# Weighing the values of an attention for four key tiles at a time in place of two, with eight probability buffers in place of four

## The chip, the cores and the metric

The kernel runs on the 8 cores of one Trainium2 chip. The cores exchange nothing: each computes its own part of the output from the same program. The metric is the device time of the slowest core, in microseconds (us).

## The reference, cut to what matters

The input is `x` of shape (2, 2048, 256). The reference adds a layer norm of an attention block to it, then a layer norm of a two-layer local-attention and feed-forward block. The change lies in the first attention, which has 16 heads of 16 channels and no mask:

```python
h = layernorm(x) + positional_encoding
q, k, v = (h @ W + b).reshape(b, s, 16, 16)        # for Wq, Wk, Wv
scores = einsum('bshd,bthd->bhst', q, k) / sqrt(16)
attn = softmax(scores, axis=-1)
out = einsum('bhst,bthd->bshd', attn, v).reshape(b, s, 256) @ Wo + bo
```

Everything after it (norms, two layers of local attention over windows of 128, gated feed-forward) is left alone by the change.

## The kernel before, in words

Four cores share a sequence. Each core computes keys and values of all 2048 tokens (16 key tiles of 128), and queries for 730 columns (`OWN`), its own tokens and the reach of the later layers. `attention` (from L87) does this in two stages: groups of 4 tiles are normalised, projected and split into three bfloat16 parts that go through a DRAM scratch, and then the 16 heads are done one after the other. `layers` follows when all of `attention` is done.

The stage of the heads has one hand-written order of work on each engine; the engines meet only in semaphores. For a head `n`:

- **Maxima.** `max_step` (L613, matmul L626) multiplies a query tile by 512 keys into one of the three PSUM banks of `ring`; DVE's `reduce` (L454, L457) takes the row maximum. A head has 24 such steps (`MSTEPS`). They run ahead: in pairs 0 to 2 of head n the last nine of head n+1, in pairs 3 to 7 the first fifteen of head n+2. After the last one `row_max` (L459) negates the maxima, TensorE turns them (`turn_max`, L630, in pair 4), DVE splits them into bfloat16 rows (`take_maxima`, L465), and a DMA puts these beside the queries, so that the scores come out with the maximum taken off.
- **Scores.** `scores(n, k)` (L654, matmul L663) makes the scores of one key tile for all 730 columns, two matmuls into one of the two buffers of `ps_s` (`S_BUFS`). ScalarE takes the exponential into one of `P_BUFS` buffers `probs` (L557), in storage that is free by then (`x_in`, `pe_in`).
- **Weighing.** `weigh` (L667, matmul L678) multiplies a key tile's probabilities by the values (32 columns a head: 16 channels, a column of ones for the sum, padding), float32, into four groups of 32 partitions of one PSUM bank `ps_o`: even key tiles into groups 0 and 1, odd ones into 2 and 3, the halves of the 730 columns apart. All of a head is summed in `ps_o`. Each float32 matmul appears as two instructions in the trace.
- **Sums.** When a head is weighed, ScalarE copies `ps_o` out (`take_sums`, L544), TensorE adds the groups and turns the result (`turn_sums`, L634, matmul L639) into a bank of the ring, and DVE divides by the sums (`normalise`, L472).

Everything that lands in the ring is a "use": use i takes bank i mod 3, and TensorE waits until DVE is done with use i-3 before it:

```python
if i >= RING:
    ten.wait_ge(ring_left, i - RING + 1)
```

TensorE's order is the loop at L689: for each head 8 pairs of key tiles, in pair p the scores of tile 2p+2, a use, the scores of tile 2p+3, a use, `weigh` of the tiles 2p and 2p+1, and the uses that are left (in pair 0 they all come ahead of `weigh`). A pair has three maxima; pair 4 has the turn ahead of them, pair 1 the sums of the head before behind them (`uses_in`, L213). Head 14 has no maxima from pair 3 on, and head 15 has none.

The other waits that meet the change: ScalarE's exponential of step k waits for the weighing of tile k-4 (`weighed`), TensorE's scores of step k for the exponential k-2, `weigh` for the exponentials of its tiles and, in a head's first call, for `sums_out`.

Of the kernel before, what the change touches and what calls it, by code (L numbers as in the profile page):

```python
# [24 lines left out]
TILES = S // P  # L25
CH = D // P
# [10 lines left out]
OWN = LATER_OUT + DEPTH * LAYER_REACH  # L37
# [49 lines left out]
def attention(nc, x, pe, wq, bq, wk, bk, wv, bv, bo, ident_d, pick_d, q_scratch, k_scratch, hidden, v_pad, ident,  # L87
# [7 lines left out]
    with ExitStack() as ctx:  # L95
        def sb(name, shape, dt=F32):
            return ctx.enter_context(nc.sbuf_tensor(name, shape, dt))

        def sem(name):
            return nc.alloc_semaphore(name=name)  # L100

        def sbs(name, shape, dt=F32):
            return [sb(f"{name}{n}", shape, dt) for n in range(2)]
# [13 lines left out]
        def planes(kind):  # L117
            return slice(kind * CH, (kind + 1) * CH)

        x_in, pe_in, h_grp = sbs("x_in", [P, G, D]), sbs("pe_in", [P, G, D]), sbs("h_grp", [P, G, D])  # L120
        h_t = sbs("h_t", [P, CH, GT])
        qk = sbs("qk", [P, 2 * CH, GT])
# [31 lines left out]
        def kinds_with(g):  # L154

            return [(kinds(g).index(kind) + 1, kind) for kind in kinds(g)]
# [5 lines left out]
        def all_stored(eng, g):  # L162
            if g >= 0:
                eng.wait_ge(stored[g % 2], 16 * sum(stores(u) for u in range(g % 2, g + 1, 2)))

        N_W, N_CONST = 16 * 3, 16 * 6
        U_BUFS, P_BUFS = 4, 4
        MCOLS = 512
        M_OF_TILE = S // MCOLS
        MSTEPS = Q_TILES * M_OF_TILE  # L170
        PAIRS = TILES // 2
        M_PER = MSTEPS // PAIRS
        LATE_PAIRS = 3
        M_EARLY = MSTEPS - LATE_PAIRS * M_PER
        S_COLS = OWN // 2
        TURN_PAIR, TURN_AT = LATE_PAIRS + 1, 0
        HALF_SLOTS = Q_TILES // 2
        halves = [(0, S_COLS), (S_COLS, OWN)]
        O_COLS = HALF_SLOTS * P
        assert OWN % 2 == 0 and M_PER * PAIRS == MSTEPS  # L180


        assert U_BUFS == 4 and P_BUFS == 4
        spare = [p[:].rearrange("p r n t -> p (r n t)") for p in part]
        k_stack = [sb(f"k_stack{u}", [P, S], BF16)[:] for u in range(2)] + [b[:, 0:S] for b in spare]
        q_stack = ([sb(f"q_stack{u}", [P, Q_TILES * P], BF16)[:] for u in range(2)]
                   + [b[:, S:S + Q_TILES * P] for b in spare])
        probs = [b[:].rearrange("p g d -> p (g d)")[:, 0:OWN] for b in (*x_in, *pe_in)]
        sums = h_grp[0][:].rearrange("p g d -> p (g d)")[:, 0:O_COLS]
        pick = sb("pick", [P, 2 * V_COLS])  # L190
        max_part = sb("max_part", [P, Q_TILES, M_OF_TILE])
# [15 lines left out]
        s_ready, exp_done, weighed, sums_out = sem("s_ready"), sem("exp_done"), sem("weighed"), sem("sums_out")  # L207
# [5 lines left out]
        def uses_in(n, pair):  # L213
            if pair < LATE_PAIRS:
                steps = [("max", n + 1, M_EARLY + pair * M_PER + i) for i in range(M_PER)]
            else:
                steps = [("max", n + 2, (pair - LATE_PAIRS) * M_PER + i) for i in range(M_PER)]
            steps = [s for s in steps if s[1] < H1]
            if pair == 1 and n > 0:
                steps.append(("sums", n - 1))  # L220
            if pair == TURN_PAIR and n + 1 < H1:
                steps.insert(TURN_AT, ("turn", n + 1))
            return steps
# [284 lines left out]
        @block.scalar  # L508
        def _(act):
            def copy_ht(g):  # L510
                ht_ps.wait(act, g)
                for c in range(CH):
                    nc.scalar.copy(h_t[g % 2][:, c], bank[g % 2][c][:]).then_inc(ht_sb.sem, 1)

            def take_part(g, i, kind, r):
                b, of = g % 2, planes(kind)
                if r == 0:
                    qk_out.wait(act, g, i * CH)
                    all_stored(act, g - 2)
                else:  # L520
                    rest_ready.wait(act, g, i)
                nc.scalar.copy(part[b][:, r, of], qk[b][:, of]).then_inc((part0, part1)[r].sem, 1)  # L522


            act.dma_start(ident[:], ident_d).then_inc(ident_loaded, 16)
            for n, w in enumerate((wq, wk, wv)):
                act.dma_start(w_sb[:, n], w.rearrange("(c p) n -> p c n", p=P)).then_inc(w_loaded, 16)
            for n, bias in enumerate((bq, bk)):
                for c in range(CH):
                    act.dma_start(b_col[:, n, c:c + 1],  # L530
                                  bias[c * P:(c + 1) * P].rearrange("(p o) -> p o", o=1)).then_inc(consts, 16)
            for row, bias in ((bv_row, bv), (bo_row, bo)):
                act.dma_start(row[:], bias.rearrange("(o n) -> o n", o=1).broadcast_to([P, D])).then_inc(consts, 16)
            copy_ht(0)
            for g in range(GROUPS):
                for i, kind in kinds_with(g):
                    take_part(g, i, kind, 0)
                if g + 1 < GROUPS:
                    copy_ht(g + 1)
                for i, kind in kinds_with(g):  # L540
                    take_part(g, i, kind, 1)


            def take_sums(n):  # L544
                act.wait_ge(weighed, (n + 1) * PAIRS)
                if n > 0:

                    act.wait_ge(ring_filled, use_at["sums", n - 1] + 1)
                nc.scalar.copy(sums, ps_o[:, 0:O_COLS]).then_inc(sums_out, 1)

            act.wait_ge(cleared, 2)
            for step in range(H1 * TILES):
                act.wait_ge(s_ready, step + 1)
                if step >= P_BUFS:

                    act.wait_ge(weighed, (step - P_BUFS) // 2 + 1)
                nc.scalar.activation(probs[step % P_BUFS].rearrange("p (m c) -> p m c", m=2),  # L557
                                     ps_s[step % S_BUFS][:, :, 0:S_COLS], ACT.Exp).then_inc(exp_done, 1)
                if step >= TILES and step % TILES == 1:
                    take_sums(step // TILES - 1)  # L560
            take_sums(H1 - 1)

        @block.tensor
        def _(ten):
# [65 lines left out]
            def turn_max(n, i):  # L630
                ten.wait_ge(neg_ready, n + 1)
                nc.tensor.transpose(use_bank(i)[0:Q_TILES, 0:P], max_neg[:, 0, :], ident[:]).then_inc(ring_filled, 1)
# [10 lines left out]
            def use(what):  # L643
                i = use_at[what]
                if i >= RING:
                    ten.wait_ge(ring_left, i - RING + 1)
                if what[0] == "max":
                    max_step(what[1], what[2], i)
                elif what[0] == "turn":
                    turn_max(what[1], i)  # L650
                else:
                    turn_sums(what[1], i)
# [11 lines left out]
                                          q_stack[u][0:STACK, m * S_COLS:(m + 1) * S_COLS], start=True, stop=True)  # L664
                mm.then_inc(s_ready, 1)

            def weigh(n, pair):  # L667

                if pair == 0:
                    ten.wait_ge(cleared, 2)  # L670
                    if n > 0:
                        ten.wait_ge(sums_out, n)
                ten.wait_ge(exp_done, n * TILES + 2 * pair + 2)
                for k in (2 * pair, 2 * pair + 1):
                    for h in (1, 0):
                        a, b = halves[h]
                        g = 2 * (k % 2) + h
                        mm = nc.tensor.matmul(ps_o[g * V_COLS:(g + 1) * V_COLS, 0:b - a], v_pad[:, n, k, :],  # L678
                                              probs[k % P_BUFS][:, a:b], start=(pair == 0), stop=(pair == PAIRS - 1),
                                              skip_group_check=True)  # L680
                mm.then_inc(weighed, 1)

# [6 lines left out]
            for n in range(H1):  # L689
                for pair in range(PAIRS):  # L690
                    uses = uses_in(n, pair)

                    later = len(uses) if pair == 0 else 2
                    for i in range(2):
                        if pair + 1 < PAIRS:
                            scores(n, 2 * pair + 2 + i)
                        elif n + 1 < H1:
                            scores(n + 1, i)
                        for what in uses[i:i + 1] if i == 0 else uses[i:later]:
                            use(what)  # L700
                    weigh(n, pair)
                    for what in uses[later:]:
                        use(what)
            use(("sums", H1 - 1))


# [1313 lines left out]
```

## Time and profile before

| | |
|---|---|
| median of 3 runs | 692.95 us (690.28 to 695.42) |
| span of the profiled execution, slowest core (core 0) | 692.7 us |
| spans of the eight cores in it | 674.4 to 692.7 us |
| PE busy | 623.0 us (90%) |
| DVE busy | 508.2 us (73%) |
| ACT busy | 360.0 us (52%) |
| POOL busy | 154.5 us (22%) |

The profile shows one execution on its slowest core; a time of its own for that execution stands nowhere beside the span, so the span is set against the three runs. PE is TensorE's matmuls, PEld its weight loads, DVE VectorE, ACT ScalarE. Matmul ends are modelled, and matmuls overlap, so a PE that is "busy" need not be at its peak: what counts below is when one matmul starts after another. The stage of the heads begins at about 95 us and ends at 377 us.

### The profile page before, as it was taken

How to read it: one execution, taken by the hardware profiler on the slowest of the kernel's cores; microseconds unless marked ns; L12 is line 12 of the kernel's file. 1: busy time of each engine (PE TensorE's matmuls, PEld its weight loads, DVE VectorE, ACT ScalarE, POOL GpSimd, SP SyncE). 2: the span in 40 equal slices, each digit the busy share in tenths (PEclk: the TensorE clock that was granted, in tenths of full speed). 3: DMA queues.
4: the chain of work that ended last, by engine and by line, in shares of the span. 5: the costliest groups of instructions: out<-in, count | busy, mean ns of one | idle time of the engine just before them, and what ended most of it. 6: DMA issues, size and time to landing. Idle time of an engine off the chain costs nothing. (4 is left out here: it accounts for less than half of the span.)

```text
span 692.7 us, 10314 instructions; the slowest of 8 cores (674.4 to 692.7 us)
## 1 busy us (share of the span) xinstructions
PE 623.0 (90%) x3678; PEld 334.1 (48%) x3678; DVE 508.2 (73%) x1170; ACT 360.0 (52%) x661; POOL 154.5 (22%) x160
## 2 busy tenths in 40 slices
PE   2968999999989999999997595799999999899985
PEld 1545133333333333333333343657666668667674
DVE  4997979899979999999940789555735746846735
ACT  1222046666666666666676043544634746745631
POOL 4642303060303200000000242062035035054011
PEclk9998579999999999999999777688888999999999
DMA  7453226342552411111000400000000000000000
GB/s 203 135 119 106 58 61 98 72 122 64 124 77 51 134 33 31 32 29 27 9 1 23 131 0 0 1 1 1 1 0 1 1 1 1 1 1 0 2 9 30
DMA packets 25970, 31.06 MB, mean 45 GB/s; under 512 B 7588, under 2 KB 22628, under 8 KB 25920
## 3 DMA queue, kind: packets, MB, share of 16 engines
q1 hardware_dynamic: 20608, 19.98, 11.7%
q0 software_dynamic: 3488, 9.32, 6.4%
q10 hardware_dynamic: 1824, 1.12, 0.6%
q8 instruction: 29, 0.48, 0.3%
q14 instruction: 21, 0.17, 0.1%
HBM read 25.42 MB, written 4.92 MB: 44 GB/s over the span
## 5 line engine op out<-in xcount | busy, mean ns | idle before, releaser
L457 DVE TENSOR_REDUCE max_part<-ps_ring 128x1 f32<-128x512 f32 (+1 forms) x384 | 241.4, 681 | 28.8 <-PE ps_ring L626 28.1
L557 ACT ACTIVATE x_in<-ps_s 128x730 f32<-128x730 f32 x128 | 93.0, 777 | 72.4 <-PE ps_s L663 72.2
L557 ACT ACTIVATE pe_in<-ps_s 128x730 f32<-128x730 f32 x128 | 92.9, 778 | 41.7 <-PE ps_s L663 39.8
L626 PE MATMUL ps_ring<-k_stack,q_stack 96*128 96x512 bf16 x192 | 78.9, 429 | 2.1 <-DVE max_part L457 1.1
L626 PE MATMUL ps_ring<-part 96*128 96x512 bf16 x192 | 71.2, 384 | 2.9 <-DMA part<-k_scratch 2.9
L663 PE MATMUL ps_s<-q_stack,k_stack 98*128 98x365 bf16 x256 | 62.0, 326 | 0.3 <-ACT x_in L557 0.3
L663 PE MATMUL ps_s<-part 98*128 98x365 bf16 x256 | 60.1, 320 | 0.2
L1310 PE MATMUL plu<-hn_t,w_sb 128*128 128x128 f32 (+3 forms) x336 | 57.4, 344 | 2.0 <-ACT hn_t L1492 1.2
L1472 ACT ACTIVATE lscores<-lscores,s_bias,s_scale 128x256 f32<-128x256 f32 x80 | 46.8, 587 | 19.7 <-DVE s_bias L1658 19.7
L1310 PEld LDWEIGHTS plu<-hn_t,w_sb 128*128 128x128 f32 (+1 forms) x336 | 47.8, 191 | 11.7 <-issue 3.3
L678 PE MATMUL ps_o<-x_in,v_pad 128*32 128x365 f32 x512 | 53.2, 487 | 0.0
L678 PE MATMUL ps_o<-pe_in,v_pad 128*32 128x365 f32 x512 | 52.5, 482 | 0.5 <-ACT pe_in L557 0.5
L626 PEld LDWEIGHTS ps_ring<-k_stack,q_stack 96*128 96x128 bf16 x192 | 19.3, 104 | 52.2 <-DVE max_part L457 40.1
L626 PEld LDWEIGHTS ps_ring<-part 96*128 96x128 bf16 x192 | 18.7, 101 | 45.1 <-DVE max_part L457 29.7
L1106 POOL TENSOR_TENSOR rnorm<-sumsq,lneg_half 128x16 f32<-128x16 f32 (+1 forms) x11 | 35.6, 3240 | 8.8 <-DVE sumsq L1611 8.0
L663 PEld LDWEIGHTS ps_s<-q_stack,k_stack 98*128 98x128 bf16 x256 | 25.2, 103 | 24.0 <-ACT pe_in L557 4.2
L663 PEld LDWEIGHTS ps_s<-part 98*128 98x128 bf16 x256 | 23.4, 101 | 27.8 <-ACT pe_in L557 7.8
L1114 POOL TENSOR_TENSOR hidden<-x_mid,b_row 128x256 f32<-128x256 f32 x10 | 7.2, 724 | 130.0 <-DVE x_mid L1689 130.0
L1505 ACT ACTIVATE gate<-plu,b_col 128x128 f32<-128x128 f32 (+3 forms) x42 | 16.7, 412 | 36.0 <-PE plu L1310 35.4
L1589 DVE SCALAR_TENSOR_TENSOR act_t<-plu,b_col,gate 128x128 f32<-128x128 f32 (+3 forms) x42 | 16.4, 404 | 24.3 <-ACT gate L1505 24.3
L1075 POOL MEMSET probs_t<- 128x76 f32 x1 | 0.2, 168 | 148.7 <-POOLq L1898 148.7
L522 ACT CAST part<-qk 128x1024 bf16<-128x1024 f32 x12 | 12.5, 1045 | 35.7 <-DVE qk L419 31.8
(194 smaller groups left out, 1059.0 us busy)
## 6 DMA issues: line engine op xcount, KB each, us to landing
k_scratch<-part SPq DMA_DIRECT2D x12, 256.0 KB, 2.8
part<-k_scratch SPq DMA_DIRECT2D x48, 64.0 KB, 2.2
wqkv_sb<-in_L_ffn_wqkv POOLq DMA_DIRECT2D x2, 1536.0 KB, 7.7
w_sb<-in_L_ffn_w POOLq DMA_DIRECT2D x2, 1364.0 KB, 7.2
k_stack<-k_scratch SPq DMA_DIRECT2D x36, 64.0 KB, 2.3
pe_in<-in_const_pe SPq DMA_DIRECT2D x4, 512.0 KB, 9.0
x_in<-in_x SPq DMA_DIRECT2D x3, 512.0 KB, 8.8
w_sb<-in_L_ffn_w POOLq DMA_DIRECT2D x2, 640.0 KB, 5.1
```

What stands on the lines that cost most here:

```text
L457: nc.vector.reduce_max(max_part[0:b - a, slot, m:m + 1], use_bank(i)[0:b - a, :], AX_X).then_inc(ring_left, 1)
L522: nc.scalar.copy(part[b][:, r, of], qk[b][:, of]).then_inc((part0, part1)[r].sem, 1)
L557: nc.scalar.activation(probs[step % P_BUFS].rearrange("p (m c) -> p m c", m=2), ps_s[step % S_BUFS][:, :, 0:S_COLS], ACT.Exp).then_inc(exp ...
L626: nc.tensor.matmul(use_bank(i)[0:b - a, :], q_stack[u][0:PAIR_ROWS, a:b], k_stack[u][0:PAIR_ROWS, m * MCOLS:(m + 1) * MCOLS], start=True, ...
L663: mm = nc.tensor.matmul(ps_s[step % S_BUFS][:, m, 0:S_COLS], k_stack[u][0:STACK, k * P:(k + 1) * P], q_stack[u][0:STACK, m * S_COLS:(m + 1 ...
L678: mm = nc.tensor.matmul(ps_o[g * V_COLS:(g + 1) * V_COLS, 0:b - a], v_pad[:, n, k, :], probs[k % P_BUFS][:, a:b], start=(pair == 0), stop= ...
L1106: nc.gpsimd.tensor_tensor(rnorm[b][:, a * HEADS:], sumsq[b][:, a * HEADS:], neg_half[:, a * HEADS:], ALU.pow).then_inc(rn_ready[b].sem, 1)
L1114: nc.gpsimd.tensor_tensor(hidden[:, w, :], x_mid[t % X_BUFS][:], lws[l].b2_row[:], ALU.add).then_inc(bias_added[b].sem, 1)
L1310: mm = nc.tensor.matmul(up_bank(i, m, n, cols), lw.w1[:, c, at:at + F_ROWS[m]], hn_t[:, c, cols], start=(c == 0), stop=(c == CH - 1), skip ...
L1472: nc.scalar.activation(scores[b][:, h], scores[b][:, h], ACT.Exp, bias=s_bias[b][:, h:h + 1], scale=s_scale[b][:, h:h + 1], accum_out=w_su ...
L1505: last = nc.scalar.activation(gate[i % 2][r, cols], up_bank(i, m, 1, cols), ACT.Gelu, bias=lw.b1_col[r, 1, m:m + 1])
L1589: last = nc.vector.scalar_tensor_tensor(act_t[r, m, cols], up_bank(i, m, 0, cols), lw.b1_col[r, 0, m:m + 1], gate[i % 2][r, cols], ALU.add ...
```

## The change

`P_BUFS` becomes 8; the four new buffers lie in `h_t` and `qk`, which are free in this stage. `weigh` takes four key tiles and is called after every second pair, so a call has 16 matmul instructions in place of 8, and a head 4 calls in place of 8. All uses of a pair now come ahead of it. ScalarE waits for the weighing of tile k-8, counted in fours, and copies a head's sums after the exponential of tile 2 of the next head, not of tile 1.

```diff
-        U_BUFS, P_BUFS = 4, 4
+        U_BUFS, P_BUFS = 4, 8
...
+        QUAD = 4
+        QUADS = TILES // QUAD
...
         probs = [b[:].rearrange("p g d -> p (g d)")[:, 0:OWN] for b in (*x_in, *pe_in)]
+        probs += [b[:].rearrange("p c t -> p (c t)")[:, 0:OWN] for b in h_t]
+        probs += [b[:, CH * half:CH * (half + 1)].rearrange("p c t -> p (c t)")[:, 0:OWN] for b in qk for half in range(2)]
...
             def take_sums(n):
-                act.wait_ge(weighed, (n + 1) * PAIRS)
+                act.wait_ge(weighed, (n + 1) * QUADS)
...
                 if step >= P_BUFS:
 
-                    act.wait_ge(weighed, (step - P_BUFS) // 2 + 1)
+                    act.wait_ge(weighed, (step - P_BUFS) // QUAD + 1)
...
-                if step >= TILES and step % TILES == 1:
+                if step >= TILES and step % TILES == 2:
                     take_sums(step // TILES - 1)
...
-            def weigh(n, pair):
-
-                if pair == 0:
+            def weigh(n, quad):
+
+                if quad == 0:
                     ten.wait_ge(cleared, 2)
                     if n > 0:
                         ten.wait_ge(sums_out, n)
-                ten.wait_ge(exp_done, n * TILES + 2 * pair + 2)
-                for k in (2 * pair, 2 * pair + 1):
+                ten.wait_ge(exp_done, n * TILES + QUAD * (quad + 1))
+                for k in range(quad * QUAD, (quad + 1) * QUAD):
                     for h in (1, 0):
                         a, b = halves[h]
                         g = 2 * (k % 2) + h
                         mm = nc.tensor.matmul(ps_o[g * V_COLS:(g + 1) * V_COLS, 0:b - a], v_pad[:, n, k, :],
-                                              probs[k % P_BUFS][:, a:b], start=(pair == 0), stop=(pair == PAIRS - 1),
+                                              probs[k % P_BUFS][:, a:b], start=(k < 2), stop=(k >= TILES - 2),
                                               skip_group_check=True)
...
                 for pair in range(PAIRS):
                     uses = uses_in(n, pair)
-
-                    later = len(uses) if pair == 0 else 2
                     for i in range(2):
...
-                        for what in uses[i:i + 1] if i == 0 else uses[i:later]:
+                        for what in uses[i:i + 1] if i == 0 else uses[i:]:
                             use(what)
-                    weigh(n, pair)
-                    for what in uses[later:]:
-                        use(what)
+                    if pair % 2 == 1:
+                        weigh(n, pair // 2)
```

## Rows read from the trace of the kernel before

**Rows 1.** Page, the span in 40 slices: PE's busy tenths and its granted clock

```profile
PE   2968999999989999999997595799999999899985
...
PEclk9998579999999999999999777688888999999999
```

**Rows 2.** Page, costliest groups: line, engine, operation, count | busy, mean ns | idle, releaser

```profile
L457 DVE TENSOR_REDUCE max_part<-ps_ring 128x1 f32<-128x512 f32 (+1 forms) x384 | 241.4, 681 | 28.8 <-PE ps_ring L626 28.1
...
L678 PE MATMUL ps_o<-x_in,v_pad 128*32 128x365 f32 x512 | 53.2, 487 | 0.0
```

**Rows 3.** Timeline of a plain pair: start us, length us, engine, line, operation, count

```profile
269.01 4.28 DVE L457 TENSOR_REDUCE max_part<-ps_ring 128x1 f32<-128x512 f32 x7 [0.18 <-PE ps_ring L626]
...
270.94 0.39 PE L626 MATMUL ps_ring<-part 96*128 96x512 bf16 x1
...
271.17 0.48 PE L663 MATMUL ps_s<-q_stack,k_stack 98*128 98x365 bf16 x2
...
271.49 0.38 PE L626 MATMUL ps_ring<-part 96*128 96x512 bf16 x1
...
271.68 1.45 ACT L557 ACTIVATE pe_in<-ps_s 128x730 f32<-128x730 f32 x2 [0.69 <-PE ps_s L663]
271.70 0.48 PE L663 MATMUL ps_s<-q_stack,k_stack 98*128 98x365 bf16 x2
...
272.02 0.38 PE L626 MATMUL ps_ring<-part 96*128 96x512 bf16 x1
...
272.33 0.82 PE L678 MATMUL ps_o<-x_in,v_pad 128*32 128x365 f32 x8
273.08 0.41 PE L626 MATMUL ps_ring<-part 96*90 96x512 bf16 x1
```

**Rows 4.** Timeline, a weighing whose next work is scores; x4 is its second half

```profile
258.96 0.82 PE L678 MATMUL ps_o<-x_in,v_pad 128*32 128x365 f32 x8
...
259.30 0.49 PE L678 MATMUL ps_o<-x_in,v_pad 128*32 128x365 f32 x4
259.72 0.49 PE L663 MATMUL ps_s<-q_stack,k_stack 98*128 98x365 bf16 x2
...
260.04 0.38 PE L626 MATMUL ps_ring<-part 96*128 96x512 bf16 x1
...
260.46 1.29 DVE L457 TENSOR_REDUCE max_part<-ps_ring 128x1 f32<-128x512 f32 x2 [0.19 <-PE ps_ring L626]
```

**Rows 5.** Timeline of the maxima ahead of the heads, where the ring is full

```profile
68.62 1.28 DVE L457 TENSOR_REDUCE max_part<-ps_ring 128x1 f32<-128x512 f32 x2
...
69.35 0.61 PE L626 MATMUL ps_ring<-k_stack,q_stack 96*128 96x512 bf16 x1 [0.18 <-DVE max_part L457]
```

**Rows 6.** Timeline, the sums of two heads that follow each other

```profile
261.87 0.78 PE L639 MATMUL ps_ring<-pick,h_grp 128*128 128x64 f32 x6
...
262.48 0.48 PE L663 MATMUL ps_s<-q_stack,k_stack 98*128 98x365 bf16 x2
...
279.75 0.78 PE L639 MATMUL ps_ring<-pick,h_grp 128*128 128x64 f32 x6
```

**Rows 7.** Timeline, the turn of the maxima on DVE and the maximum behind it

```profile
267.65 0.27 DVE L467 CAST max_rows<-ps_ring 6x128 bf16<-6x128 f32 x1
...
268.16 0.67 DVE L457 TENSOR_REDUCE max_part<-ps_ring 128x1 f32<-128x512 f32 x1
```

**Rows 8.** Timeline of PE in head 15, where there are no maxima

```profile
364.98 0.82 PE L678 MATMUL ps_o<-pe_in,v_pad 128*32 128x365 f32 x8
...
366.46 0.82 PE L678 MATMUL ps_o<-x_in,v_pad 128*32 128x365 f32 x8
...
368.18 0.82 PE L678 MATMUL ps_o<-pe_in,v_pad 128*32 128x365 f32 x8
```

**Rows 9.** Waits in 100 to 360 us: total us, times, longest us

```profile
PE ps_ring L626 <- DMA part<-k_scratch: 2.9, 1, 2.9
```

**Rows 10.** Core 4 after a longer wait of this kind: busy us of PE, PEld, DVE, ACT, POOL; clock, DMA, GB/s

```profile
195.00:207.00 12.00, 7.12 (x31) 2.06 (x32) 3.52 (x7) 2.34 (x3) 0.00 (x0) 0.57 0.34 64
```

More of the change, by code:

```diff
@@ L180, in attention @@
         assert OWN % 2 == 0 and M_PER * PAIRS == MSTEPS
-        assert U_BUFS == 4 and P_BUFS == 4
+        assert U_BUFS == 4 and P_BUFS == 8
         spare = [p[:].rearrange("p r n t -> p (r n t)") for p in part]
```

## The prediction

> **What bounds the kernel now.** I read the page's slices first: PE is busy in nine tenths or more of nearly every slice from about 95 to 350 us, the stage of the heads, at a granted clock of nine tenths or more, so the full level of 2.4 GHz [rows 1]. Since busy PE time is modelled, I then went to the timeline of one plain pair and read starts only. A maximum starts at 270.94, scores at 271.17, a maximum at 271.49, scores at 271.70, a maximum at 272.02, the weighing at 272.33, the next pair at 273.08 [rows 3]. Nothing is left open between them: the pair, 2.14 us, is TensorE's issue from end to end. DVE is close behind: its 384 reductions [rows 2] run one every 0.60 us when they queue (seven in 4.28 us: six steps and one length of 0.68 [rows 3]), 1.80 us for the three of a pair. So TensorE sets the pace with DVE 0.34 us a pair behind it, and the reader should see that the three ring banks need only hold DVE's work through a weighing of 0.75 us. The sums of two heads start 17.88 us apart [rows 6]: that is a head, and the stage runs serially ahead of the layers, so what a head gains or loses shows in the end.
>
> **The change, part by part.**
>
> *The steps as rows give them.* Maximum to scores 0.22 (271.49 to 271.70); scores to maximum 0.32 (271.70 to 272.02); maximum to weighing 0.31; weighing to what follows 0.75 [rows 3]. Inside a weighing the second four instructions start 0.33 after the first, and scores start 0.42 after those [rows 4]. Two maxima in a row I put 0.22 apart, as a maximum and scores.
>
> *What it removes on TensorE.* A weighing of 16 instructions has four waves: three steps of 0.33 and a last of 0.42, 1.41 us against 2 × 0.75. One entry of 0.31 becomes 0.22. So 0.18 us less a quad (two pairs), 4.10 against 4.28. That waves three and four keep the 0.33 step no row shows. The nearest are the second wave's 0.33 and the 0.42 of a wave before other work; I take 0.33, and 0.42 once a call would add 0.09 us × 64 calls = 6 us. Below 0.33 a gain of the same size is as far as I go: 6 us.
>
> *What it adds: a wait at the ring.* TensorE now issues six maxima and then stays away from the ring for a weighing of 1.41 us. Count from a quad's first maximum, M1 at 0. DVE has run dry and starts its reduction 0.42 later (260.04 to 260.46 [rows 4]); the next two follow 0.60 apart, so the third starts at 1.62. The sixth maximum needs the bank of the third. Where the ring is full, a maximum starts 0.73 after the start of the reduction that frees its bank (68.62 to 69.35 [rows 5]). So M6 cannot start before 2.35. TensorE by itself would reach it at 2.06: 0.54 to M2 (0.22 + 0.32), 0.22 to M3, 0.54 to M4, 0.54 to M5, 0.22 to M6. Then 0.31 to the weighing, 1.41 through it, 0.32 through the scores: M1 of the next quad at 4.39, against 2 × 2.14 = 4.28. DVE's sixth reduction starts at 1.62 + 3 × 0.60 = 3.42 and ends at 4.10; the next one can start at 4.39 + 0.42, so DVE has run dry again and the pattern repeats. TensorE waits 0.29 us for DVE, then DVE 0.7 us for TensorE. Behind the waiting maximum in TensorE's queue stands the whole weighing, and behind that all scores.
>
> *Scores behind exponentials.* Two score buffers also have to last. Scores at a quad's start are followed by an exponential 0.51 later (271.17 to 271.68), the next 0.67 behind it (two in 1.45, one 0.78 [rows 3]). The first scores go out at -0.32, the second exponential runs from 0.86 to 1.64, and the fourth scores, ready at 1.52, wait for it until 1.70 (0.06 for the release, as in rows 5: 0.73 less 0.68 of a reduction). These 0.18 us end ahead of M6's ring wait and cost nothing beside it. If the ring wait were gone, this would be late next: M6 at 2.24, a quad of 4.28, all of the saving used up.
>
> *The quad with the turn (pairs 4, 5).* The turn takes the first place in the ring and DVE needs 0.51 for it (267.65 to 268.16 [rows 7]). M1 stands about 0.43 later, the chain behind it is unchanged: 4.82.
>
> *The quad with the sums (pairs 0, 1).* The sums are a seventh use ahead of the weighing and need the fourth reduction's bank: 1.62 + 0.60 + 0.73 = 2.95. They take 0.61 (261.87 to 262.48 [rows 6]) and 0.09 for the entry (0.31 against 0.22), so the weighing starts at 3.65, and the quad has 3.65 + 1.41 + 0.32 = 5.38.
>
> *A head* is 2 × 4.39 + 4.82 + 5.38 = 18.98 against 17.88 [rows 6]: 1.10 more. Fourteen heads: 15.4 us.
>
> *The pairs without maxima* (13 of them). Weighings start 1.48 and 1.72 us apart, 3.20 in two pairs [rows 8]. In the new order two scores go out at once, exponentials start at 0.51 and 1.18, the third scores wait for the end of the first (0.51 + 0.78 + 0.06 = 1.35), the fourth for the second (2.02), the weighing starts at 2.43, the next quad at 3.84. That is 0.64 × 6.5 = 4.2 us more. ScalarE has nothing to do during the last part of a weighing.
>
> *Ends.* Head 0 has no weighing in pair 0, so its first one comes about a microsecond earlier. Minus 1.
>
> *Costs of nothing.* The exponential waits for the weighing of tile k-8, two calls back, which has ended. The later copy of the sums is covered: `turn_sums` stands a whole pair behind it; without that cover its copy of 0.48 us a head would be 8 us. The order of uses on DVE, the loads on SP and the weight loads on POOL move only with the pace. One wait for keys from DRAM, 2.9 us on core 0 [rows 9], has about one us more time per head to land: minus 1, between 0 and minus 3.
>
> *Sum.* 15.4 + 4.2 - 1 - 1 = 17.6, about 18. The profiled execution's span is 692.7, 0.3 below the median of the runs, so both give **711 us**.
>
> **The rivals.**
>
> *TensorE's issue decides, and neither the ring nor the exponentials hold it (faster).* The place is M6: if it starts at 2.06, the saving of 0.18 us a quad stands, 64 × 0.18 = 12 us, so 681. It decides from the point at which M6 waits under 0.18 us. For it: an entry to and exit from the weighing cost 0.09 each above other steps, and half of them go. Against it: the wait follows from three banks, 0.60 a reduction and 0.73 to the release, each seen in a row. The Trainium skill, TensorEngine Tiling (Array Packing), Key Properties, says that a change of tiling mode drains TensorE; the two 0.09 steps agree with that. By that rule alone fewer changes of mode would bring the 681.
>
> *The ring lets go early, and the exponentials hold TensorE (no change).* The plain quads then cost 4.28 as before; the 13 pairs without maxima keep their 4 us, head 0 gives 1 back: 696. It decides if M6 starts at 2.24, a tenth of a microsecond under the forecast, which speaks for it; against it, the head's other two quads would still carry a turn and the sums.
>
> *The four tiles do not go as one block (the change doesn't do what it says).* The third wave comes 0.42 or more after the second: plus 6, so 717. For it, no row of 16. Against, the second wave's weights are loaded in the shadow of the first.
>
> *TensorE's clock falls in the waits.* After a wait of some 6 us for keys, core 4 shows a granted clock of 0.57 over 12 us [rows 10], so mostly the lower level, 1.2 GHz. In the pairs without maxima TensorE would have about 2.6 us of issue in 3.84; at half that clock it is 5.2, plus 1.4 × 6.5 = 9, so 720. Against: the new waits are 0.3 to 0.9 us long and matmuls stand on both sides.
>
> *The layers give some back.* The granted clock of core 0 in the nine slices after the heads is six to eight tenths [rows 1], and other cores end up to 18 us earlier. A stage of heads with more waits might leave that clock higher, by some of those 18 us: I price it at 3 to 13, so 698 at the fewest. Nothing shown ties the two, and it could as well go the other way.
>
> **How the numbers follow.** Forecast (705 to 716): 0.73. Block in two 0.08, clock 0.05, layers give back 0.06 (0.03 of it within 1%), exponentials alone 0.03, TensorE alone 0.05. A measurement of this kernel tells about 1%, 7 us, from no change. So slower 0.73 + 0.08 + 0.05 + 0.03 = 0.89, same 0.06, faster 0.05. The range runs from 700, which takes in most of the fourth rival and 3 us of the DMA wait, to 719, which takes in the second; the fast rival stays outside with the one at 696.
>
> **What would show it.** Right: DVE idle about 0.7 us in each plain quad ahead of a first reduction; the sixth maximum starting about 0.73 us after the third reduction started; weighings 4.4, 4.8, 4.4 and 5.4 us apart in a head, 3.8 where maxima are missing; a head of 19.0 us. Wrong: M6 starting 0.22 after M5 and quads of 4.1 us; M6 held until 2.24 with the fourth scores late and no more; a third wave far from 0.33; a stage of heads under 285 us.

## The result and the profile after

The changed kernel takes 708.51 us (median of 4 runs, 706.81 to 711.19) against 691.84 us (median of 4, 690.28 to 695.42): a ratio of 1.0247, 95% interval 1.02 to 1.0294, so 17 us slower. The forecast was 711 us, within 700 to 719. In some executions the cores of a die show a lower granted clock and take longer; the times given below are of executions without that, except where a lower clock is named beside them.

The page of the changed kernel, with the lines that answer to [rows 1, 2]:

```profile
PE   2969899899998999999998748679999999999885
...
PEclk9977559899998999999999988879999999999999
...
L461 DVE TENSOR_REDUCE max_part<-ps_ring 128x1 f32<-128x512 f32 (+1 forms) x384 | 237.2, 681 | 54.1 <-PE ps_ring L630 54.1
```

TensorE still looks busy in the heads. The line to read is DVE's: the 384 reductions are as long as before, but the engine now sat idle 54.1 us ahead of them, against 28.8 [rows 2], all of it waiting for TensorE. On core 5, which loses nothing to transfers, it is 41.9 us; most of the rest is what core 0 loses to transfers, told below.

A plain quad of the changed kernel on core 0, timeline, without DMA issues and, but for one, without weight loads:

```profile
291.60 0.82 PE L682 MATMUL ps_o<-x_in,v_pad 128*32 128x365 f32 x8
...
292.24 0.80 PE L682 MATMUL ps_o<-pe_in,v_pad 128*32 128x365 f32 x8
...
292.96 0.49 PE L667 MATMUL ps_s<-q_stack,k_stack 98*128 98x365 bf16 x2
...
293.29 0.38 PE L630 MATMUL ps_ring<-part 96*128 96x512 bf16 x1
...
293.49 1.45 ACT L561 ACTIVATE qk<-ps_s 128x730 f32<-128x730 f32 x2 [1.82 <-PE ps_s L667]
...
293.70 3.08 DVE L461 TENSOR_REDUCE max_part<-ps_ring 128x1 f32<-128x512 f32 x5 [0.69 <-PE ps_ring L630]
...
294.99 0.49 PE L667 MATMUL ps_s<-part 98*128 98x365 bf16 x2
...
295.32 0.72 PE L630 MATMUL ps_ring<-part 96*128 96x512 bf16 x2
295.64 0.10 PEld L630 LDWEIGHTS ps_ring<-part 96*128 96x128 bf16 x1 [0.38 <-DVE max_part L461]
295.96 0.51 PE L682 MATMUL ps_o<-h_t,v_pad 128*32 128x365 f32 x4
```

Where [rows 3] show a pair closed from end to end, this quad has two holes. DVE stands idle for 0.69 us (0.7 was worked out) until the first maximum after the block, at 293.29, can be reduced at 293.70. The other hole is TensorE's: the two maxima of 295.32 would take 0.59 in a row, as two of them do where nothing holds them, and take 0.72, because the second starts about 295.64, 2.35 after the first maximum of the quad: its weights are loaded only then, and what they waited for is a reduction on DVE. That is the forecast's 2.35 for M6. The fourth scores go out at 294.99, just after the second exponential's end, also as worked out. The weighings start 4.36 apart, against 4.30 for the same two pairs before.

The quad with the sums on core 0:

```profile
298.07 3.70 DVE L461 TENSOR_REDUCE max_part<-ps_ring 128x1 f32<-128x512 f32 x6 [0.69 <-PE ps_ring L630]
...
300.61 0.88 PE L643 MATMUL ps_ring<-pick,h_grp 128*128 128x64 f32 x6
301.42 0.51 PE L682 MATMUL ps_o<-x_in,v_pad 128*32 128x365 f32 x4
```

The sums start 2.54 after DVE's first reduction, which is three reductions of 0.60 and the 0.73 of [rows 5]; from the sums to the weighing it takes 0.81, where 0.70 was put.

The end of the stage, without maxima:

```profile
396.86 0.82 PE L682 MATMUL ps_o<-h_t,v_pad 128*32 128x365 f32 x8
...
400.67 0.82 PE L682 MATMUL ps_o<-x_in,v_pad 128*32 128x365 f32 x8
```

Quads 3.81 apart, where two pairs took 3.20 [rows 8].

From the starts of all weighings, between one weighing of a head and the next (pairs of before taken in twos):

```
quad ending with        pairs 3    pairs 5 (turn)   pairs 7    next head's pair 1 (sums)   a head
before (two pairs)       4.92           4.39          4.30             4.27                 17.88
changed                  4.37           4.79          4.37             5.46                 18.99
forecast                 4.39           4.82          4.39             5.38                 18.98
```

In the kernel before the sums stand behind the weighing of pair 1, so their time counts in the first column there and in the last one after the change.

What the slowest core adds to this is less regular. The spans of the changed kernel:

```profile
core 0: 707.0 us, clock 0.932
...
core 5: 694.3 us, clock 0.944
```

Core 5 loses no time to transfers after head 0. Core 0 waits for rows of maxima that come by DMA, in two places, and some of the work behind them runs at a lower clock. In the list of waits from 100 to 405 us this stands as:

```profile
PE ps_s L667 <- DMA part<-max_rows: 5.5, 2, 3.2
```

By the starts of its weighings core 0 loses 5.5 us in head 1 and 5.2 us in head 5. Its layers in turn took 302.9 us from the last weighing's start, against 318.5 before (692.7 less 374.2).

### The profile page after: what moved, and what is told of

It is laid out like the page before. It is cut to its first block and busy times, and to the rows that moved or that the text cites. A ratio compares the mean times of both kernels' runs of the same rounds, so it can differ in the third digit from the quotient of the medians.

```text
span 707.0 us, 10310 instructions; the slowest of 8 cores (692.4 to 707.0 us)
## 1 busy us (share of the span) xinstructions
PE 623.2 (88%) x3678; PEld 331.9 (47%) x3678; DVE 504.7 (71%) x1170; ACT 355.5 (50%) x661; POOL 154.1 (22%) x160
## 5 line engine op out<-in xcount | busy, mean ns | idle before, releaser
L461 DVE TENSOR_REDUCE max_part<-ps_ring 128x1 f32<-128x512 f32 (+1 forms) x384 | 237.2, 681 | 54.1 <-PE ps_ring L630 54.1
L561 ACT ACTIVATE qk<-ps_s 128x730 f32<-128x730 f32 x64 | 46.4, 777 | 63.9 <-PE ps_s L667 63.9
L630 PE MATMUL ps_ring<-k_stack,q_stack 96*128 96x512 bf16 x192 | 75.4, 432 | 3.1 <-DVE max_part L461 2.1
L561 ACT ACTIVATE pe_in<-ps_s 128x730 f32<-128x730 f32 x64 | 48.4, 783 | 49.6 <-PE ps_s L667 49.6
L630 PE MATMUL ps_ring<-part 96*128 96x512 bf16 x192 | 67.2, 392 | 1.7 <-DVE max_part L461 1.6
L561 ACT ACTIVATE x_in<-ps_s 128x730 f32<-128x730 f32 x64 | 46.6, 777 | 32.2 <-PE ps_s L667 32.2
L1311 PE MATMUL plu<-hn_t,w_sb 128*128 128x128 f32 (+3 forms) x336 | 53.4, 328 | 2.0 <-ACT hn_t L1493 1.2
L1311 PEld LDWEIGHTS plu<-hn_t,w_sb 128*128 128x128 f32 (+1 forms) x336 | 45.0, 181 | 10.7 <-issue 3.0
L561 ACT ACTIVATE h_t<-ps_s 128x730 f32<-128x730 f32 x64 | 47.1, 783 | 2.0 <-PE ps_s L667 0.9
L667 PEld LDWEIGHTS ps_s<-part 98*128 98x128 bf16 x256 | 18.9, 99 | 57.0 <-issue 24.7
L667 PEld LDWEIGHTS ps_s<-q_stack,k_stack 98*128 98x128 bf16 x256 | 19.5, 99 | 47.3 <-issue 24.2
```

Of the source, the lines that this page charges most:

```text
L461: nc.vector.reduce_max(max_part[0:b - a, slot, m:m + 1], use_bank(i)[0:b - a, :], AX_X).then_inc(ring_left, 1)
L630: nc.tensor.matmul(use_bank(i)[0:b - a, :], q_stack[u][0:PAIR_ROWS, a:b], k_stack[u][0:PAIR_ROWS, m * MCOLS:(m + 1) * MCOLS], start=True, ...
L667: mm = nc.tensor.matmul(ps_s[step % S_BUFS][:, m, 0:S_COLS], k_stack[u][0:STACK, k * P:(k + 1) * P], q_stack[u][0:STACK, m * S_COLS:(m + 1 ...
L1311: mm = nc.tensor.matmul(up_bank(i, m, n, cols), lw.w1[:, c, at:at + F_ROWS[m]], hn_t[:, c, cols], start=(c == 0), stop=(c == CH - 1), skip ...
```

## The experiments

Two theories stood against each other from the start. The ring theory is that of the forecast: TensorE's sixth maximum waits for the bank of the third; DVE then runs dry in the long block; where there are no maxima the two score buffers do the same with ScalarE. The rivals say that the block of 16, the new buffers, or the exponentials cost the time. The verdicts rest on the profiles more than on the times. "The stage" is the time from the first to the last matmul of the weighings, 293.4 us in the changed kernel on core 5.

**Only the buffers.**

```diff
-        U_BUFS, P_BUFS = 4, 4
+        U_BUFS, P_BUFS = 4, 8
...
+        probs += [b[:].rearrange("p c t -> p (c t)")[:, 0:OWN] for b in h_t]
+        probs += [b[:, CH * half:CH * (half + 1)].rearrange("p c t -> p (c t)")[:, 0:OWN] for b in qk for half in range(2)]
```

> The kernel before with eight probability buffers in h_t and qk beside the old four, weighing still by pairs. Ring theory (the new time is TensorE waiting for the bank of the third maximum): the buffers do nothing, since no exponential waited for a weighing; within 1% of before, a head of 17.9 us, weighings 2.14 us apart in plain pairs. Rival (the exponentials or the matmuls are slower on the new buffers): part of the 17 us comes back here, 700 or more, exponentials longer than 0.78 us.

Three plain weighings, that read the new buffers among others:

```profile
250.33 0.82 PE L680 MATMUL ps_o<-pe_in,v_pad 128*32 128x365 f32 x8
...
252.47 0.82 PE L680 MATMUL ps_o<-h_t,v_pad 128*32 128x365 f32 x8
...
254.63 0.82 PE L680 MATMUL ps_o<-qk,v_pad 128*32 128x365 f32 x8
```

They lie 2.14 and 2.16 apart, as before, on old and new buffers alike. The time, 694.5 against 685.8 us in one execution each, tells nothing: cores 0 and 1 ran heads 0 to 4 of the 694.5 at a granted clock of 0.81 (21.21 us a head) and took 692.8 and 691.8, the other six 677.0 to 683.6. So it ran again.

> The kernel before with eight probability buffers, a second time, since the first comparison was too wide to tell 1%. Ring theory: within 1% of before. Rival (the new buffers cost time): 1.5% or more over it.

681.3 and 684.4 against 683.3: no difference. The buffers alone do nothing.

**The last maximum behind the block.**

```diff
                     uses = uses_in(n, pair)
+                    later = 2 if pair % 2 == 1 else len(uses)
...
-                        for what in uses[i:i + 1] if i == 0 else uses[i:]:
+                        for what in uses[i:i + 1] if i == 0 else uses[i:later]:
                             use(what)
                     if pair % 2 == 1:
                         weigh(n, pair // 2)
+                    for what in uses[later:]:
+                        use(what)
```

> The changed kernel, but in odd pairs the last maximum (and the sums) come behind the block of 16, as before the change. Ring theory: a maximum lands 0.3 us earlier after a block, so DVE starts earlier and the banks come free earlier; worked on from the same steps, a head takes 18.4 us in place of 19.0, with the sums' quad the one that gains, and the whole 8 us less than the changed kernel, about 700. Rival (the block of 16 itself is slow, or the exponentials hold TensorE): the place of one maximum changes nothing, 708.

The first reduction after a block here, with DVE's idle time ahead of it:

```profile
295.54 0.39 PE L630 MATMUL ps_ring<-k_stack,q_stack 96*128 96x512 bf16 x1
...
295.97 0.69 DVE L461 TENSOR_REDUCE max_part<-ps_ring 128x1 f32<-128x512 f32 x1 [0.23 <-PE ps_ring L630]
```

DVE is idle for 0.23 us in place of 0.69. Quads of 4.55, 4.25, 4.63 and 4.86: a head of 18.29 (18.4 was expected). On a core that loses nothing to transfers (core 1) the stage is 284.0 us against 293.4. The whole took 689.9 to 696.7 us in four executions, against 685.8 for before on that chip. So the order around the block is worth 9 of some 19 us by which the stage got longer.

**Half of the reductions' width.** This leaves out half of the work of the maxima.

```diff
-                nc.vector.reduce_max(max_part[0:b - a, slot, m:m + 1], use_bank(i)[0:b - a, :], AX_X).then_inc(ring_left, 1)
+                nc.vector.reduce_max(max_part[0:b - a, slot, m:m + 1], use_bank(i)[0:b - a, 0:MCOLS // 2], AX_X).then_inc(ring_left, 1)
```

> The changed kernel with DVE's maxima taken over 256 of the 512 keys of a step, which leaves out half of the maxima's work (the softmax stays a softmax, shifted by another number). A reduction should take 0.33 to 0.35 us in place of 0.60. Ring theory: the wait for the bank goes, and the fourth scores' wait for the second exponential is what is left: plain quads of 4.28 us, a head of 18.1, 12 us less than the changed kernel, 696. Rival (TensorE's own issue decides): no change, 708. Rival (nothing else holds it once the ring is free): plain quads of 4.10, 690 or less.

A plain quad:

```profile
293.13 0.82 PE L682 MATMUL ps_o<-x_in,v_pad 128*32 128x365 f32 x8
...
295.02 1.45 ACT L561 ACTIVATE qk<-ps_s 128x730 f32<-128x730 f32 x2 [2.05 <-PE ps_s L667]
...
296.53 0.49 PE L667 MATMUL ps_s<-part 98*128 98x365 bf16 x2
...
296.85 0.59 PE L630 MATMUL ps_ring<-k_stack,q_stack 96*128 96x512 bf16 x2
...
297.38 0.82 PE L682 MATMUL ps_o<-h_t,v_pad 128*32 128x365 f32 x8
```

The last two maxima follow each other at once now (0.59 for both), so the ring lets go. But the fourth scores still start at 296.53: 1.51 after the first exponential, 0.67 + 0.78 + 0.06. The quad is 4.25, a head 18.01 (4.28 and 18.1 were expected), the stage 280.4 us, 13.0 less. So the second wait stands where the first one covered it. The whole took 680.6 to 685.0 us, more below 708 than the 12 us expected: the maxima ahead of the heads got shorter too, and the first weighing begins at 89.6 to 93.9 us in place of 96.7 to 99.8. That part had been left out of the expectation, and the 708 holds what core 0 lost to transfers.

**Half of the exponentials.** The other half of the probabilities stays what it was.

```diff
-                nc.scalar.activation(probs[step % P_BUFS].rearrange("p (m c) -> p m c", m=2),
-                                     ps_s[step % S_BUFS][:, :, 0:S_COLS], ACT.Exp).then_inc(exp_done, 1)
+                nc.scalar.activation(probs[step % P_BUFS].rearrange("p (m c) -> p m c", m=2)[:, 0:1],
+                                     ps_s[step % S_BUFS][:, 0:1, 0:S_COLS], ACT.Exp).then_inc(exp_done, 1)
```

> The changed kernel with the exponentials taken over one half of the 730 columns, which leaves out half of them. An exponential should take about 0.48 us in place of 0.78. Ring theory: nothing changes where there are maxima (4.38 a plain quad, 19.0 a head), as the wait for the bank covers the exponentials; only the quads without maxima go from 3.81 to 3.2, so 4 us less than the changed kernel, 704. Rival (the two score buffers hold TensorE everywhere): every quad gets shorter, 695 or less.

A plain quad, and two weighings of head 15:

```profile
281.50 0.82 PE L682 MATMUL ps_o<-x_in,v_pad 128*32 128x365 f32 x8
...
285.87 0.82 PE L682 MATMUL ps_o<-h_t,v_pad 128*32 128x365 f32 x8
...
381.06 0.82 PE L682 MATMUL ps_o<-x_in,v_pad 128*32 128x365 f32 x8
...
384.26 0.82 PE L682 MATMUL ps_o<-h_t,v_pad 128*32 128x365 f32 x8
```

4.37 where there are maxima, unchanged, and 3.20 where there are none, down from 3.81. The stage is 289.7 us at the least, 3.7 less (4 expected); the whole took 696.7 us and, with cores 2 and 3 at a clock of 0.92, 702.2. In the changed kernel as it stands, then, ScalarE sets the pace at the end of the stage only.

**Both cuts, on the changed kernel and on the one before.** The edits are the two above.

> The changed kernel with half of the reductions' width and half of the exponentials' left out, both cuts together. Ring theory and the second wait behind it (scores behind exponentials): with both gone only TensorE's issue is left, so that the saving of the block of 16 shows at last: plain quads of 4.08 to 4.10, a head of 17.1, the last weighing about 30 us earlier after the first than in the changed kernel. Rival (a block of 16 has a cost of its own, such as later waves of more than 0.33 us): plain quads of 4.2 or more.

```profile
294.61 0.82 PE L682 MATMUL ps_o<-x_in,v_pad 128*32 128x365 f32 x8
...
295.98 0.49 PE L667 MATMUL ps_s<-part 98*128 98x365 bf16 x2
...
298.65 0.82 PE L682 MATMUL ps_o<-h_t,v_pad 128*32 128x365 f32 x8
```

Plain quads of 4.03 to 4.04 and a head of 17.02; the stage 263.2 us, 30.2 less. Beside it the kernel before with the same cuts:

> The kernel before with the same two cuts (half of the reductions' and half of the exponentials' width left out). Ring theory: TensorE's issue set the pace already, so nothing changes where there are maxima: pairs of 2.14, a head of 17.9; only the pairs without maxima go from 1.48 and 1.72 to 1.48. Rival (before was held by DVE as well): a head well under 17.5.

```profile
266.56 0.82 PE L678 MATMUL ps_o<-pe_in,v_pad 128*32 128x365 f32 x8
...
268.70 0.82 PE L678 MATMUL ps_o<-x_in,v_pad 128*32 128x365 f32 x8
...
270.86 0.82 PE L678 MATMUL ps_o<-pe_in,v_pad 128*32 128x365 f32 x8
```

Its pairs stay at 2.14 and 2.16 and its heads at 17.88; its stage is 274.4 to 277.9 us. The whole took 664.6 us with blocks of 16, 673.5 and 675.4 with blocks of 8. So the block of 16 does save TensorE 0.27 us a quad (4.30 against 4.03), and with the buffers' limits out of the way the change is a gain of some 9 us. Where there are maxima, the kernel before was held by neither DVE nor ScalarE: with half of their work gone its pairs are no shorter.

**Pairs again at the end.** Where a quad has no maxima, `weigh` is called for two tiles; the counts of `weighed` follow from a table of blocks.

```diff
+        def no_maxima(n, quad):
+            return n == H1 - 1 or (n == H1 - 2 and quad >= 2)
...
-                    if pair % 2 == 1:
-                        weigh(n, pair // 2)
+                    if (n, 2 * pair + 1) in blocks:
+                        weigh(n, blocks[n, 2 * pair + 1])
```

> The changed kernel, but weighing by pairs again where a quad has no maxima (heads 14 from its third quad, and 15). If the exponentials behind two score buffers cost the 4 us there: weighings 1.48 and 1.72 us apart again at the end, 3 us less from first to last weighing than in the changed kernel, the rest unchanged at 4.37, 4.79, 4.37 and 5.46. Rival (blocks of 16 are no worse there): no change in that stretch.

At the end weighings are 1.48 and 1.71 apart again in head 15 (1.60 in head 14); the rest is unchanged. The stage is 290.7 us on a core that loses nothing to transfers, 2.7 less, where 3 were expected. The whole took 701.0 us and, with cores 2 and 3 at a clock of 0.91 to 0.92, 709.2.

**Another order for blocks of 16.** On top of the last edit, a maximum comes directly behind the block, and the others are spread between the scores:

```diff
-                for pair in range(PAIRS):
-                    uses = uses_in(n, pair)
...
+                for quad in range(QUADS):
+                    uses = uses_in(n, 2 * quad) + uses_in(n, 2 * quad + 1)
+                    if no_maxima(n, quad):
+                        ahead = (0, 1, 1, 1)
+                    elif any(what[0] == "sums" for what in uses):
+                        ahead = (1, 2, 4, 6)
+                    else:
+                        ahead = (1, 2, 4, 5)
...
```

`ahead[i]` is how many uses have gone out ahead of the i-th scores; the rest follow the fourth.

> Blocks of four tiles with another order: a maximum directly behind the block, then scores with one or two maxima between them, one maximum ahead of the block; pairs where there are no maxima. Ring theory with the exponentials as the second limit: the ring's wait goes nearly, the two score buffers then hold a plain quad at 4.28; about 15 us less than the changed kernel from first to last weighing, and still 5 us more than before the change. Rival (order is not what costs): within 3 us of the changed kernel.

> Blocks of four tiles in the spread order with pairs at the end, a second time, for its time against before. By the heads of its first profile (18.11 us against 17.88) and its slower end it should be 4 to 5 us over the kernel before where no transfer disturbs, so within 1% of it or just over; the changed kernel stood 2.5% over.

```profile
255.67 3.67 DVE L474 TENSOR_REDUCE max_part<-ps_ring 128x1 f32<-128x512 f32 x6 [0.38 <-PE ps_ring L643]
...
259.92 3.67 DVE L474 TENSOR_REDUCE max_part<-ps_ring 128x1 f32<-128x512 f32 x6 [0.57 <-PE ps_ring L643]
```

All six reductions of a quad now run in one go, 4.25 from one quad to the next. The stage is 279.1 us on a core without losses: 14.3 less than in the changed kernel (15 expected; 2.7 of them are the pairs at the end), and some 5 more than before, whose 276.6 (core 1 less its loss of 1.2) holds a pair of 2.6 that comes ahead of the first block of 16. The whole took 688.0 us in the first run, and 685.4, 686.9 and 687.9 in the second, where before took 683.3. It stands within about 1% of before, not ahead of it.

**The weights' loads begun later.** In the changed kernel, and in the one before:

```diff
-                pool.wait_ge(s_ready, (2 * n + 1) * TILES)
+                pool.wait_ge(s_ready, (2 * n + 9) * TILES)
```

> The changed kernel with the four bulk loads of the layers' weights begun at the scores of heads 9, 11, 13 and 15 in place of 1, 3, 5 and 7. In the changed kernel's profile some cores lose 5 us in head 1 and 5 us in head 5, and none elsewhere after head 0. If TensorE's waits there come from rows and keys that land late beside the weights' traffic: no such loss in heads 1 to 8 on any core, and now and then one in heads 9 and 13. Rival (the waits belong to those heads' own loads): heads 1 and 5 still show them. Plain quads stay at 4.37 in either case.

> The kernel before (pairs, four buffers) with the weight loads begun at the scores of heads 9, 11, 13 and 15. In its profile every core lost 1 to 9 us in head 5. If that is the weights' traffic: no core loses anything in head 5, heads of 17.88 throughout or a small loss in heads 9 and 13, first to last weighing 276 to 278 us on all cores in place of 278 to 286, and the slowest core 4 to 6 us under the kernel before. Rival (the loss only moves to heads 9 and 13): no gain.

With blocks of 16 the losses of heads 1 and 5 are gone on every core; one core loses 0.5 us in head 9. The quads stay at 4.37; the time is 698.7 and 699.4 us, where before took 683.3, so the slowdown is there without the losses. In the kernel before the loss moved with the loads, out of head 5 (1 to 9 us) into heads 9 and 13 (1 to 10 us together), and the time stayed: ratio 1.0041, interval 0.9982 to 1.01. Core 3 waits for no transfer from 100 to 240 us, and from 240 to 380 us twice:

```profile
PE ps_ring L626 <- DMA part<-k_scratch: 7.0, 2, 6.0
```

So the losses come with the weights' traffic, and for the kernel before the rival was right. Why the heads 9 and 13 lose next to nothing with blocks of 16 is not settled.

## Why the prediction was right, and where it was not

**TensorE's saving.** Put at 0.18 us a quad; with the limits cut away it is 0.27 (4.03 against 4.30). The steps were right in kind: a wave inside the block takes 0.32 (0.64 for two), and the scores follow the last one sooner than worked out, 1.36 us after the block's start against 1.41. The Trainium skill, TensorEngine Tiling (Array Packing), Key Properties, says that a change of tiling mode drains the engine; the cut pair of kernels is in line with that: half as many changes go with 0.27 us less a quad. No run here separates a drain from what else the entry to a block costs.

**The wait at the ring.** Three banks, 0.60 a reduction and 0.73 to the release gave M6 at 2.35; the trace has 2.35. Halving the reductions removed it, and moving one maximum halved the loss. The fast rival, 681 us, fell on exactly that.

**The exponentials as what is late next.** Put at 4.28 a quad once the ring is free; 4.25 in the run with half reductions, 4.03 once both were cut.

**The quads with turn and sums.** 4.79 for 4.82, and 5.46 for 5.38: the entry from the sums into the block was taken 0.11 too short. A head: 18.99 for 18.98.

**The end.** 3.81 for 3.84. With 14 heads of 1.11 more and 6.5 quads of 0.61 more the stage gets longer by 15.5 + 4.0, less about 1 in head 0: 18.5 in all. Measured from head 0's first scores to the start of the last weighing, on cores that lose nothing, it is 299.0 (core 5) against 280.6 (core 1 of before, less its loss of 1.2), 18.5 more.

**Head 0.** The microsecond of "Ends" was there in part: the first block starts 6.2 to 6.9 us after the first scores, where the second pair's weighing stood 7.0 to 7.6 after them. But on cores 0, 1 and 7 the first quad then ran in part at the lower level of the clock, 1.2 GHz (0.50 granted over 99.1 to 102.7 us on core 0), and took 6.0 to 6.1 us in place of 4.37. The forecast had nothing for these 1.7 us.

**The wait for transfers: wrong.** The step "about one us more time per head to land: minus 1, between 0 and minus 3" looked at one wait only, that for keys in head 5 [rows 9]. That one did get smaller: in the profile's lists every core of the kernel before waits for keys once, for 1.0 to 6.1 us, and no core of the changed kernel does. But the scores' wait for the rows of maxima was left out. On core 0 it cost 5.5 us in head 1 and 5.2 us in head 5, against 3.0 lost before: plus 7.7 on the slowest core, not minus 1. On six of the other seven cores the losses after head 0 fell, from 1.2 to 9.2 us to 0 to 4.9; on core 3 they rose from 1.1 to 5.0. These are one execution of each kernel.

**The layers giving some back.** This rival came in beside the forecast: on core 0 the layers took 15.6 us less, at a granted clock of 0.94 from 404 to 707 us in the profile after, against 0.87 from 374 to 693 us before. The runs speak against the change as its cause: cores 2 to 5 had 299 to 303 us in the profile of before too, and with blocks of 8 all eight cores had 299 to 306 in the second run of the buffers alone and in that of the kernel before with late loads. It was core 0 of the profile before that had a low clock there.

**The total.** From profile to profile core 0's span went from 692.7 to 707.0, 14.3 more: 1.8 ahead of head 0's scores, 28.1 from there to the last weighing (18.5 of the pattern, 7.7 of transfers, 1.7 in the first quad), and 15.6 less in the layers. So the pattern of the heads is the forecast's, within 0.1 us a head; that the total of 17 came so near to 18 is in part luck, since some 11 us that had not been foreseen in and ahead of the heads met 15.6 us less behind them.

In the forecast's sentence on its range, "the fourth rival" is the layers' and "the second" the block's that falls apart, by the times that the two bounds take in.

## What to carry to other kernels

A longer block on one engine needs buffers that last its neighbours through it: here three banks and two score buffers held 1.8 and 1.45 us of work, and a block of 0.75 us fitted behind them while one of 1.4 us, behind a run of maxima, did not. Count the distance from the last release to the block and from the block to the next hand-over before counting the saving inside it; where buffers can't grow, spread the hand-overs evenly, which with pairs at the end got 14.3 of some 19 us back here. And ask what limit stands behind the one that is removed: the saving appeared only when both were gone.

## What was not expected of the hardware

Waits for small transfers beside bulk loads differ widely from core to core in one execution: in the changed kernel, waits for rows of 1.5 KB, with the lower clock behind them, cost core 0 10.7 us in two heads and core 5 nothing. On core 3, after such a wait of TensorE, the granted clock was 0.66 over 205 to 215 us, part of it at the lower level of 1.2 GHz. The stretch on core 3, its columns being its length, PE, PEld, DVE, ACT and POOL busy, then the clock, the DMA share and GB/s:

```profile
205.00:215.00 10.00, 8.29 (x37) 2.84 (x37) 4.52 (x8) 4.06 (x7) 0.00 (x0) 0.66 0.14 40
```
